# First head's score row spread across partitions by TensorE, and the first tile's node products ahead of the second tile's turns

## The chip, the cores and the metric

The kernel runs on one core of a Trainium2 chip. The time is the device time of one execution in microseconds. A core has a matrix engine (TensorE, PE in the rows; PEld is its weight load), VectorE (DVE), ScalarE (ACT), GpSimd (POOL) and a queue engine for transfers (SyncE, SP). Each engine works through its own instructions in order, and they meet through semaphores: an instruction may wait until a counter has reached a number, and may raise one when it is done. TensorE writes only to PSUM, eight banks of 128 partitions x 512 f32, called `ps` here.

## The reference, cut to what matters

A graph attention layer on 2048 nodes with 16 heads, and after it a layer of 8 experts. The change lies ahead of and in the start of the attention:

```python
def _L0_gnn_ref(x, adj, W_seq, a1, a2, W_out, b_out):     # x (2048, 512), already normalised
    seq = (x @ W_seq).reshape(N, H, DH)                    # H = 16, DH = 32
    score1 = jnp.einsum('nhd,d->hn', seq, a1)
    score2 = jnp.einsum('nhd,d->hn', seq, a2)
    scores = score1[:, :, None] + score2[:, None, :]
    scores = jax.nn.leaky_relu(scores, negative_slope=ALPHA)
    scores = scores + (1.0 - adj)[None, :, :] * MASK_VAL
    attn = jax.nn.softmax(scores, axis=-1)
    hidden = jnp.einsum('hij,jhd->ihd', attn, seq).reshape(N, D_IN)
    ...
x = x + _L0_gnn_ref(_layernorm(x, axis=-1), adj, ...)
x = x + _L0_ffn_ref(_layernorm(x, axis=-1)[None], ...)[0]
```

## The kernel before, in words

It is written by hand, one instruction list for each engine; nothing but the order in the code and the semaphores sets what runs when. The stages that matter:

**Preparing (to about 90 us).** The 2048 nodes are 16 tiles of 128. Ahead of the tiles, TensorE turns (transposes) the weight matrix `wseq_sb` (L1109) and multiplies it with the two score vectors (`weigh_scores`, L1119: 16 products of 8 columns, each with a full 128x128 weight load). VectorE then splits that result into a high and a low part (`wcat_hi`, `wcat_lo`, the last of them raises `w_score_ready`). For each tile, `prepare` runs on each engine: VectorE centres x (`xn`), ScalarE converts the adjacency rows to bf16 with their degree (`adj_b`, `deg_ready`, L532), VectorE adds a link to rows of degree 0 and scales them (L755, L756, `adjb_ready`), TensorE turns `xn` (L1097) and the 16 blocks of `adj_b` (L1137), ScalarE and VectorE take the turned halves out of PSUM (`xnT_hi` L536, `xnT_lo` L760, `adjT` L538 and L699), and TensorE makes the node products of the tile, 24 products of 272 columns (L1102). On TensorE, body t of the loop turns tile t-1 and then makes the products of tile t-2. The product's two PSUM banks go to `seq` and `scores`.

**Hand-over (90 to 104 us).** TensorE turns the first scores into four pieces of 16 x 512 in PSUM banks 0 to 3 (L1155). ScalarE copies them to `s1T` (L557), SP writes that to a buffer in DRAM (L382) and reads it back, one head's row broadcast to 128 partitions, into `a_row0` and `a_row1` (L388). Meanwhile VectorE finds the largest second score of each head; TensorE turns `bmax` (L1167) and spreads the 16 maxima to all partitions by a product with ones (L1169), then runs 26 products whose result nobody reads (`keep_awake`, L1093). VectorE and ScalarE make the exponentials, and VectorE the first head's table (`values` L803, `split` L812 and L813, `table_ready`).

**Heads (100 to 472 us).** For each head and each of 16 tiles j, a mask of 128 x 2048 says where the score is positive: ScalarE makes 11 of them as a steep relu of `a_row` (L583), VectorE 5 as a comparison (`above`, L860) and the AND with the adjacency for all 16 (`mask`, L872). TensorE multiplies masks (L1192) and the adjacency (L1177, L1183) with the tables. For head 0 it first goes through all 16 tiles of the adjacency for the upper half of the nodes (128 products, L1183), then waits for masks. At the end of a head ScalarE copies half the sums out (L575), VectorE adds and clears (L820, L822), and the next head's products start behind that. ScalarE's first five relus of head 1 wait for the buffers of head 0 and for `a_row1`.

What follows (projection, routing, experts) is untouched.

Of the kernel before, what the change touches and what calls it, by code (L numbers as in the profile page):

```python
# [46 lines left out]
P = 128  # L47
# [56 lines left out]
def gnn_moe(nc, x, adj, W_seq, a1, a2, W_out, b_out, router_w, w1, w2, out):  # L104
# [25 lines left out]
    with ExitStack() as ctx:  # L130
# [20 lines left out]
        def after(name, shape, dt):  # L151
            return at(cursor[0], name, shape, dt)
# [6 lines left out]
        ones = after("ones", [H, P], F32)  # L159
        ones_b = after("ones_b", [P, P], BF16)  # L160
# [135 lines left out]
        seq_last, scaled = sem("seq_last"), sem("scaled")  # L296
        s1_turned, s1T_ready, s1T_out = sem("s1_turned"), sem("s1T_ready"), sem("s1T_out")
# [60 lines left out]
        def _(sp):  # L358
# [26 lines left out]

            def load_a(h, k):
                wait(sp, mask_ready, (h - 1) * T)
                sp.dma_start(a_row[k][:], s1T_dram[bass.ds(h, 1), :].broadcast_to([P, N])).then_inc(a_row_in[k], 16)  # L388
            load_a(0, 0)
# [69 lines left out]
        def _(pool):  # L459
            pool.memset(a_blocks[:], 0.0).then_inc(blank, 1)  # L460
            pool.memset(ident[:], 0.0).then_inc(pool_step, 1)
# [49 lines left out]
        def _(act):  # L511
# [65 lines left out]
            def head(h):  # L577
                k = h % 2
                act.wait_ge(a_row_in[k], (h // 2 + 1) * 16)
# [115 lines left out]
        def _(dve):  # L695
# [35 lines left out]

            def prepare(t, m):
                k, q = m % 2, 1 - m % 2
                if live(t, 0, T):
# [5 lines left out]
                    if isinstance(t, int) and t == 0:  # L740
                        for b in range(2):
                            dve.wait_ge(wseq_turned, b + 1)
                            copy(wseqT[:, b, :], ps[:, WSEQT_BANKS[b], :]).then_inc(wseqT_ready, 1)
                        for half in range(2):
                            s = slice(half * DK // 2, (half + 1) * DK // 2)
                            dve.wait_ge(wseq_hi_ready, half + 1)
                            dve.tensor_tensor(wcat_lo[:, s, :, 0:HC], wseq_sb[:, s, :].rearrange("p k (g c) -> p k g c", c=HC),
                                              wcat_hi[:, s, :, 0:HC].bitcast(F32), ALU.subtract).then_inc(wseq_ready, 1)
                        ws = ps[:, 3, 0:DK * 2 * H].rearrange("p (k g h) -> p k g h", k=DK, g=2)
                        dve.wait_ge(score_weights, 1)  # L750
                        copy(wcat_hi[:, :, :, HC:HC + H], ws).then_inc(w_score_hi, 1)
                        dve.wait_ge(w_score_hi, 1)
                        dve.tensor_tensor(wcat_lo[:, :, :, HC:HC + H], ws, wcat_hi[:, :, :, HC:HC + H].bitcast(F32), ALU.subtract).then_inc(w_score_ready, 1)
                    dve.wait_ge(deg_ready, t + 1)
                    steps.done(dve.tensor_scalar(lonely[:, k:k + 1], deg[:, k:k + 1], 0.0, None, ALU.is_equal))  # L755
                    dve.tensor_scalar(adj_b[k][:], adj_b[k][:], lonely[:, k:k + 1], LINK, ALU.add, ALU.mult).then_inc(adjb_ready, 1)  # L756
# [97 lines left out]
            def head(h):  # L854
# [7 lines left out]
                dve.wait_ge(a_row_in[k], (h // 2 + 1) * 16)  # L862
# [225 lines left out]
        def _(pe):  # L1088
# [15 lines left out]

            for b in range(DK):
# [17 lines left out]
            def prepare(t, k):  # L1123
                q = 1 - k
# [14 lines left out]
                if live(t, 2, T):  # L1139
                    if isinstance(t, int) and t == 2:  # L1140
                        pe.wait_ge(wseq_ready, 2)
                    pe.wait_ge(xnT_ready, t - 1)
                    wait(pe, seq_ready, t - 3)
                    if isinstance(t, int) and t == 2:
                        pe.wait_ge(w_score_ready, 1)
                    for g in range(2):
                        for d in range(DK):
                            ins = product(ps[:, 2 + 4 * k + g, 0:HC + H], xnT_hi[k][:, d, :], xnT_lo[k][:, d, :],
                                          wcat_hi[:, d, g, :], wcat_lo[:, d, g, :], d == 0, d == DK - 1)
                    ins.then_inc(seq_product, 1)  # L1150
# [220 lines left out]
```

## Time and profile before

| | us |
|---|---|
| median of 3 runs | 952.18 (951.84 to 955.78) |
| profiled execution, its own time | 951.05 |
| its span in the profile | 949.3 |
| TensorE busy, share of the span | 897.9, 95% |
| VectorE busy | 748.0, 79% |
| ScalarE busy | 715.5, 75% |

The chain that ended last is TensorE for 70% and ScalarE for 18% of the span; 2% of it are transfers. Rows of the trace give a start and a duration in us from the span's start; a duration of a product contains the way through the array, so that products that follow each other overlap, and the distance between their starts is what each costs.

### The profile page before, as it was taken

What the parts mean: (1) busy time and instruction counts of PE and PEld (TensorE: products, weight loads), DVE (VectorE), ACT (ScalarE), POOL (GpSimd) and SP (SyncE); (2) the same over time, 40 slices, a digit from 0 to 9 for tenths busy, and PEclk for the clock granted to TensorE, in tenths of its full rate; (3) what the DMA queues carried; (4) which work ended last, traced back from release to release, by engine and by line L of the source; (5) the groups of instructions that cost most, each with busy time, mean ns of one, the idle gap of its engine ahead of it and who ended that gap; (6) DMA issues with size and microseconds to landing.
All of it is one profiled execution on the core that took longest, in us unless ns stands there. A gap on an engine that the chain in (4) does not pass through costs nothing.

```text
span 949.3 us, 23094 instructions
## 1 busy us (share of the span) xinstructions
PE 897.9 (95%) x9820; PEld 826.2 (87%) x9820; DVE 748.0 (79%) x1068; ACT 715.5 (75%) x722; POOL 41.6 (4%) x54
## 2 busy tenths in 40 slices
PE   5999799999999999999999938999999999999996
PEld 5999799999999999999978827888888888888885
DVE  5997899999999999998888838858676676768570
ACT  5896799999999999999768755756566574748470
POOL 0000000000000000000000340000000000000000
PEclk8999999999999999999999968999999999999998
DMA  8881711111111111111093373565657565657500
GB/s 283 305 298 51 268 46 46 47 46 48 46 46 47 46 46 56 43 74 70 2 368 131 123 256 131 178 221 179 233 185 246 179 219 177 230 184 245 180 22 14
DMA packets 54330, 133.28 MB, mean 140 GB/s; under 512 B 4018, under 2 KB 4018, under 8 KB 50144
## 3 DMA queue, kind: packets, MB, share of 16 engines
q1 hardware_dynamic: 51296, 124.22, 37.9%
q0 software_dynamic: 2560, 7.75, 2.1%
q8 instruction: 70, 1.15, 0.5%
q14 instruction: 20, 0.16, 0.1%
q10 hardware_dynamic: 384, 0.00, 0.0%
HBM read 115.66 MB, written 16.97 MB: 140 GB/s over the span
## 4 chain that ended last, share of the span: by engine, by line
PE 70%; ACT 18%; DVE 5%; issue 3%; DMA 2%; POOL 1%; SPq 0%; POOLq 0%; ACTq 0%; DVEq 0%
PE ps L1102 27%; ACT relu L583 17%; PE ps L1317 13%; PE ps L1192 12%; PE ps L1319 7%; PE ps L1177 3%; PE ps L1183 3%; PE ps L1097 2%; PE ps L1137 1%; DVE both L820 1%; PE ps L1249 1%; DMA wseq_sb<-in_L_gnn_W_seq_dram 1%; ACT both L575 1%; DVE mask L872 0%; DMA a_row<-s1T_dram 0%
## 5 line engine op out<-in xcount | busy, mean ns | idle before, releaser
L1192 PE MATMUL ps<-tables,mask 128*128 128x132 f16 x4096 | 353.2, 222 | 10.1 <-DVE ps L822 5.4
L583 ACT ACTIVATE relu<-a_row,steep_b 128x2048 fp8e4<-128x2048 f32 x176 | 334.8, 1990 | 5.4 <-DMA a_row<-s1T_dram 5.4
L1192 PEld LDWEIGHTS ps<-tables,mask 128*128 128x128 fp8e4 x4096 | 313.4, 98 | 12.3 <-issue 6.6
L1317 PE MATMUL ps<-xT,w_hi 128*128 128x512 f32 x512 | 181.6, 396 | 1.4 <-DVE xT L1042 1.4
L1177 PE MATMUL ps<-tables,adjT 128*128 128x132 f16 x1536 | 180.5, 223 | 0.0
L1036 DVE TENSOR_TENSOR w_lo<-w_raw,w_hi 128x2048 fp32r<-128x2048 f32 x64 | 144.6, 2290 | 43.9 <-ACT w_hi L630 35.1
L1177 PEld LDWEIGHTS ps<-tables,adjT 128*128 128x128 fp8e4 x1536 | 145.5, 98 | 0.0
L1319 PE MATMUL ps<-xT,w_lo 128*128 128x256 f32 x512 | 145.4, 284 | 0.0
L872 DVE TENSOR_TENSOR mask<-relu,adjT 128x512 int32<-128x512 int32 x176 | 119.3, 684 | 6.1 <-ACT relu L583 6.0
L630 ACT ACTIVATE w_hi<-w_raw 128x2048 fp32r<-128x2048 f32 x64 | 119.4, 1906 | 0.0
L1317 PEld LDWEIGHTS ps<-xT,w_hi 128*128 128x128 f32 x512 | 97.0, 189 | 24.3 <-DVE xT L1042 1.8
L860 DVE TENSOR_SCALAR above<-a_row,neg_b 128x2048 uint8<-128x2048 f32 x80 | 102.4, 1280 | 0.0
L1102 PE MATMUL ps<-w_hi,h_hi 128*128 128x512 f32 x256 | 101.6, 397 | 0.0
L1102 PE MATMUL ps<-w_hi,h_lo 128*128 128x512 f32 x256 | 101.0, 395 | 0.0
L1102 PE MATMUL ps<-w_lo,h_hi 128*128 128x512 f32 x256 | 101.0, 394 | 0.0
L1319 PEld LDWEIGHTS ps<-xT,w_lo 128*128 128x128 f32 x512 | 97.0, 189 | 0.3
L670 ACT ACTIVATE h_sum_scores<-ps 128x512 f32<-128x512 f32 x24 | 14.3, 594 | 95.1 <-PE ps L1319 95.1
L1183 PE MATMUL ps<-tables,adjT 128*128 128x66 f16 x1024 | 64.5, 195 | 0.5 <-issue 0.5
L1183 PEld LDWEIGHTS ps<-tables,adjT 128*128 128x128 fp8e4 x1024 | 62.5, 98 | 0.6 <-issue 0.6
L1102 PEld LDWEIGHTS ps<-w_hi,h_lo 128*128 128x128 f32 x256 | 48.2, 188 | 11.3
L1102 PEld LDWEIGHTS ps<-w_lo,h_hi 128*128 128x128 f32 x256 | 48.3, 189 | 10.9
L1102 PEld LDWEIGHTS ps<-w_hi,h_hi 128*128 128x128 f32 x256 | 48.2, 188 | 10.9
(173 smaller groups left out, 1235.1 us busy)
## 6 DMA issues: line engine op xcount, KB each, us to landing
w_raw<-in_L_ffn_w_dram SPq DMA_DIRECT2D x64, 1024.0 KB, 5.3
adj_in<-in_adj_dram SPq DMA_DIRECT2D x16, 1024.0 KB, 6.2
a_row<-s1T_dram SPq DMA_DIRECT2D x16, 1024.0 KB, 4.7
slots_dram<-slot_init SPq DMA_DIRECT2D x1, 4128.0 KB, 20.3
slot_rows<-slots_dram SPq DMA_DIRECT2D x16, 258.0 KB, 2.8
x_in<-in_x_dram SPq DMA_DIRECT2D x16, 256.0 KB, 6.3
rows<-in_x_dram SPq DMA_DIRECT2D x4, 1024.0 KB, 9.1
out_dram<-rows SPq DMA_DIRECT2D x16, 256.0 KB
```

The source lines that it names most:

```text
L583: act.activation(relus[n][:], a_row[k][:], ACT.Relu, scale=STEEP, bias=steep_b[:, h, j:j + 1], saturate=False).then_inc(relu_ready, 1)
L630: act.activation(hi[:], raw[:], ACT.Copy).then_inc(w_hi_ready, 1)
L860: dve.tensor_scalar(above[:], a_row[k][:], neg_b[:, h, j:j + 1], EDGE, ALU.is_gt, ALU.mult).then_inc(above_ready, 1)
L872: dve.tensor_tensor(masks[(h * T + j) % NM][:].bitcast(I32), source[:].bitcast(I32), adjT[:, j, :].bitcast(I32), ALU.bitwise_and).then_inc ...
L1036: dve.tensor_tensor(lo[:], raw[:], hi[:].bitcast(F32), ALU.subtract).then_inc(w_ready, 1)
L1097: ins = pe.transpose(ps[:, dst_bank, d * P:(d + 1) * P], src[:, d * P:(d + 1) * P], ident[:])
L1102: ins = pe.matmul(dst, a, b, start=first and n == 0, stop=last and n == 2, skip_group_check=True)
L1177: ins = pe.matmul(node_ps[:, n, DC:7 * DC].rearrange("p (k b c) -> p k b c", k=2, b=3)[:, :, 0:3:2, :], adjT[:, j, cols].bitcast(F8), tabl ...
L1183: ins = pe.matmul(node_ps[:, n, (1 + 3 * g) * DC:(4 + 3 * g) * DC].rearrange("p (b c) -> p b c", b=3)[:, 0:3:2, :], adjT[:, j, cols].bitca ...
L1192: return pe.matmul(node_ps[:, n, at0:at0 + 2 * VC], masks[(h * T + j) % NM][:, cols].bitcast(F8), tables[:, h % NB, j, :], start=first, st ...
L1317: pe.matmul(ps[:, bank, :], w1_hi[c][:, d, cols], xT[k][:, d, :, :].rearrange("p a c -> p (a c)"), start=(d == 0), stop=False, skip_group_ ...
L1319: ins = pe.matmul(ps[:, bank, 0:C], w1_lo[c][:, d, cols], xT[k][:, d, 0, :], start=False, stop=(d == DK - 1), skip_group_check=True)
```

## The change

Four edits, with the instruction lists before and after for two places.

1. Head 0's row no longer comes back from DRAM. GpSimd makes `first_row`, 16 x 128 with ones in row 0 and zeros below; TensorE multiplies it with each of the four pieces of `s1T` (`spread_row`), which puts row 0 on all 128 partitions in banks 0 to 3; ScalarE copies the four banks into `a_row0` (`keep_row`). The writes of `s1T` to DRAM stay, as heads 1 to 15 still read it. The load of `a_row1` now stands behind `first_row_in`.
2. `keep_awake(4, 26)` becomes `keep_awake(4, 10)`.
3. `keep_awake(0, 8)` stands ahead of the turning of the weights.
4. In the preparation, VectorE's link of tile 0 stands ahead of its wait for `weigh_scores` (`link`), and TensorE makes the products of tile 0 ahead of the turns of tile 1 (`node_products`, `turn_tile`); all later tiles keep their order.

```diff
@@ sync
             sp.wait_ge(s1T_out, 32)
             sp.wait_ge(seq_last, 1)
 
+            sp.wait_ge(first_row_in, 4)
+
             def load_a(h, k):
...
-            load_a(0, 0)
             load_a(1, 1)
@@ gpsimd
             pool.memset(a_blocks[:], 0.0).then_inc(blank, 1)
+            pool.memset(first_row[:], 0.0).then_inc(blank, 1)
+            pool.wait_ge(blank, 2)
+            pool.memset(first_row[0:1, :], 1.0).then_inc(blank, 1)
@@ scalar
             evict_seq(T - 1, last).then_inc(seq_last, 1)
 
+            def keep_row(g):
+                act.wait_ge(row_spread, g + 1)
+                act.activation(a_row[0][:, g * 512:(g + 1) * 512], ps[:, g, :], ACT.Copy).then_inc(first_row_in, 1)
+            keep_row(0)
+
             act.wait_ge(args_ready, 1)
             act.activation(sumB[2][:], sumB[0][:], ACT.Exp).then_inc(exps_ready, 1)
             act.activation(sumB[3][:], sumB[0][:], ACT.Exp, scale=ALPHA).then_inc(exps_ready, 1)
+            keep_row(1)
             act.wait_ge(args_ready, 2)
             act.activation(ratio[:], sumB[4][:], ACT.Exp, scale=ALPHA - 1.0).then_inc(exps_ready, 1)
+            keep_row(2)
+            keep_row(3)
@@ vector, prepare
                         ws = ps[:, 3, 0:DK * 2 * H].rearrange("p (k g h) -> p k g h", k=DK, g=2)
+                        link(0, 0)
                         dve.wait_ge(score_weights, 1)
@@ tensor
+            keep_awake(0, 8)
             for b in range(DK):
...
+            def prepare(t, k):
+                q = 1 - k
+                if isinstance(t, int) and t == 2:
+                    node_products(t, k)
+                turn_tile(t, q)
+                if live(t, 2, T) and not (isinstance(t, int) and t == 2):
+                    node_products(t, k)
...
             pe.transpose(ps[0:H, 4, 0:P], bmax[:], ident[:]).then_inc(bmax_turned, 1)
+
+            def spread_row(g):
+                pe.wait_ge(s1T_ready, g + 1)
+                pe.matmul(ps[:, g, :], first_row[:], s1T[:, g * 512:(g + 1) * 512], start=True, stop=True).then_inc(row_spread, 1)
+            spread_row(0)
             pe.wait_ge(bdiag_ready, 1)
             pe.matmul(ps[:, 5, 0:H], ones[:], bdiag[:], start=True, stop=True).then_inc(bmax_spread, 1)
-            keep_awake(4, 26)
-            pe.wait_ge(s1T_ready, 4)
+            for g in range(1, 4):
+                spread_row(g)
+            keep_awake(4, 10)
+            pe.wait_ge(first_row_in, 4)
+            pe.wait_ge(seq_last, 1)
```

Head h now waits for `a_row_in[k]` at `(h // 2 + k) * 16`, since buffer 0 has one load less, and head 0 waits for `first_row_in` at 4, on ScalarE and VectorE alike.

TensorE around tiles 0 and 1 of the preparation, before (`xn_125` and `adj_b_123` are tile 1's, `adj_b_122` tile 0's, then tile 2's):

```order
L1137 MATMUL ps<-ident_b,adj_b_122 128x128 x16
L1097 MATMUL ps<-ident,xn_125 128x128 x4
L1137 MATMUL ps<-ident_b,adj_b_123 128x128 x16
L1102 MATMUL ps<-wcat_hi,xnT_hi_134 128x272
L1102 MATMUL ps<-wcat_lo,xnT_hi_134 128x272
...
L1102 MATMUL ps<-wcat_hi,xnT_lo_136 128x272
L1097 MATMUL ps<-ident,xn_124 128x128 x4
L1137 MATMUL ps<-ident_b,adj_b_122 128x128 x16
```

The same place after (names and lines are shifted: `xn_126` and `adj_b_124` are tile 1's, `adj_b_123` tile 0's, then tile 2's):

```order
L1162 MATMUL ps<-ident_b,adj_b_123 128x128 x16
L1127 MATMUL ps<-wcat_hi,xnT_hi_135 128x272
L1127 MATMUL ps<-wcat_lo,xnT_hi_135 128x272
...
L1127 MATMUL ps<-wcat_hi,xnT_lo_137 128x272
L1122 MATMUL ps<-ident,xn_126 128x128 x4
L1162 MATMUL ps<-ident_b,adj_b_124 128x128 x16
L1122 MATMUL ps<-ident,xn_125 128x128 x4
L1162 MATMUL ps<-ident_b,adj_b_123 128x128 x16
```

The turns of tile 1 went from ahead of the 24 products of tile 0 to behind them, so the turns of tiles 1 and 2 now follow each other with no products between.

ScalarE at the hand-over, before (`sumB` and `ratio` are the exponentials):

```order
L557 ACTIVATE s1T<-ps 16x512 [waits s1_turned] x4
L546 ACTIVATE seq<-ps 128x512
L561 ACTIVATE sumB_141<-sumB_139 128x256 [waits args_ready]
L562 ACTIVATE sumB_142<-sumB_139 128x256
L564 ACTIVATE ratio<-sumB_143 128x256 [waits args_ready]
```

And after:

```order
L563 ACTIVATE s1T<-ps 16x512 [waits s1_turned] x4
L552 ACTIVATE seq<-ps 128x512
L568 ACTIVATE a_row_107<-ps 128x512 [waits row_spread]
L572 ACTIVATE sumB_142<-sumB_140 128x256 [waits args_ready]
L573 ACTIVATE sumB_143<-sumB_140 128x256
L568 ACTIVATE a_row_107<-ps 128x512 [waits row_spread]
L576 ACTIVATE ratio<-sumB_144 128x256 [waits args_ready]
L568 ACTIVATE a_row_107<-ps 128x512 [waits row_spread] x2
```

Four copies of 128 x 512 came in, one ahead of the first exponential, one ahead of the ratio, two behind it.

## Rows read from the trace of the kernel before

**Rows 1.** Chain of waits at the hand-over: start us, us, what

```profile
91.01 2.03 ACT s1T L557 x4
93.05 3.40 DMA s1T_dram<-s1T
96.47 4.38 DMA a_row<-s1T_dram
100.93 2.88 ACT relu L583 x2
```

**Rows 2.** Timeline of ScalarE, 91 to 131 us: start, us, instruction, [idle before <-releaser]

```profile
92.94 0.57 ACT L546 ACTIVATE seq<-ps 128x512 f32<-128x512 f32 x1
94.29 0.42 ACT L561 ACTIVATE sumB<-sumB 128x256 f32<-128x256 f32 x1 [0.79 <-DVE sumB L790]
95.14 0.42 ACT L564 ACTIVATE ratio<-sumB 128x256 f32<-128x256 f32 x1
...
100.93 30.40 ACT L583 ACTIVATE relu<-a_row,steep_b 128x2048 fp8e4<-128x2048 f32 x16 [5.37 <-DMA a_row<-s1T_dram]
```

**Rows 3.** Timeline of TensorE, 92 to 116 us

```profile
92.12 0.27 PE L1167 MATMUL ps<-ident,bmax 128*16 128x128 f32 x1
...
93.02 0.39 PE L1169 MATMUL ps<-bdiag,ones 16*128 16x16 f32 x2 [0.63 <-DVE bdiag L786]
...
93.34 6.07 PE L1093 MATMUL ps<-ident 128*128 128x128 f32 x52
...
99.89 4.19 PE L1183 MATMUL ps<-tables,adjT 128*128 128x66 f16 x128 [0.48 <-issue]
...
112.58 2.62 PE L1192 MATMUL ps<-tables,mask 128*128 128x132 f16 x40 [2.60 <-DVE mask L872]
```

**Rows 4.** Timeline of VectorE, 98 to 132 us

```profile
98.53 1.26 DVE L813 SCALAR_TENSOR_TENSOR tables<-tables,value 128x1056 f16<-128x1056 f16 x1
103.07 0.69 DVE L872 TENSOR_TENSOR mask<-relu,adjT 128x512 int32<-128x512 int32 x1 [3.28 <-ACT relu L583]
...
106.75 0.69 DVE L872 TENSOR_TENSOR mask<-relu,adjT 128x512 int32<-128x512 int32 x1 [0.59 <-ACT relu L583]
```

**Rows 5.** Busy time by stretch: PE, PEld, DVE, ACT, POOL, PEclk, DMA, GB/s

```profile
104.00:133.00 29.00, 23.48 (x387) 22.32 (x383) 28.25 (x39) 28.59 (x18) 0.00 (x0) 1.00 0.52 188
133.00:156.00 23.00, 22.96 (x392) 22.99 (x393) 21.33 (x29) 21.39 (x13) 0.00 (x0) 1.00 0.12 48
```

**Rows 6.** Timeline of TensorE in the preparation, 8 to 26 us

```profile
8.31 3.25 PE L1109 MATMUL ps<-ident,wseq_sb 128*128 128x128 f32 x14 [1.35 <-DMA wseq_sb<-in_L_gnn_W_seq_dram]
...
12.34 3.86 PE L1119 MATMUL ps<-a_blocks,wseqT 128*128 128x8 f32 x32
...
17.76 1.89 PE L1137 MATMUL ps<-ident_b,adj_b 128*128 128x128 bf16 x16 [1.56 <-DVE adj_b L756]
...
25.72 0.60 PE L1097 MATMUL ps<-ident,xn 128*128 128x128 f32 x4
```

**Rows 7.** Timeline of VectorE in the preparation, 16 to 26 us

```profile
16.23 0.29 DVE L699 TENSOR_SCALAR wcat_hi<-ps 128x128 fp32r<-128x128 f32 x1 [3.39 <-PE ps L1119]
...
17.61 0.69 DVE L705 BATCH_NORM_STATS2 stats<-x_in 128x6 f32<-128x512 f32 x1
...
19.91 0.68 DVE L760 TENSOR_TENSOR xnT_lo<-ps,xnT_hi 128x512 fp32r<-128x512 f32 x1
...
24.54 1.21 DVE L699 TENSOR_SCALAR adjT<-ps 128x1024 uint8<-128x1024 bf16 x1
```

**Rows 8.** Chain of waits in the preparation: node products of tiles 0, 1 and 2

```profile
22.82 3.07 PE ps L1102 x24
...
27.22 3.08 PE ps L1102 x24
...
31.62 3.07 PE ps L1102 x24
```

**Rows 9.** Busy time by stretch, as in rows 5: TensorE's clock where it changes

```profile
16.00:16.50 0.50, 0.20 (x1) 0.10 (x1) 0.27 (x1) 0.50 (x3) 0.00 (x0) 0.50 0.86 360
...
23.00:23.50 0.50, 0.50 (x6) 0.50 (x6) 0.46 (x3) 0.50 (x2) 0.00 (x0) 1.00 0.69 115
```

More of the change, by code:

```diff
@@ L159, in gnn_moe @@
         ones = after("ones", [H, P], F32)
+        first_row = after("first_row", [H, P], F32)
         ones_b = after("ones_b", [P, P], BF16)
@@ L296, in gnn_moe @@
         seq_last, scaled = sem("seq_last"), sem("scaled")
+        row_spread, first_row_in = sem("row_spread"), sem("first_row_in")
         s1_turned, s1T_ready, s1T_out = sem("s1_turned"), sem("s1T_ready"), sem("s1T_out")
@@ L578, in head @@
                 k = h % 2
-                act.wait_ge(a_row_in[k], (h // 2 + 1) * 16)
+                if h > 0:
+                    act.wait_ge(a_row_in[k], (h // 2 + k) * 16)
+                else:
+                    act.wait_ge(first_row_in, 4)
                 for n, j in enumerate(ACT_TILES):
@@ L730, in scale_scores, with link @@
                 steps.done(dve.tensor_reduce(bmax_parts[:, nth - 1, :], scores[:, s, H:2 * H].rearrange("p t h -> p h t"), AX.X, ALU.max))
+            def link(t, k):
+                dve.wait_ge(deg_ready, t + 1)
+                steps.done(dve.tensor_scalar(lonely[:, k:k + 1], deg[:, k:k + 1], 0.0, None, ALU.is_equal))
+                dve.tensor_scalar(adj_b[k][:], adj_b[k][:], lonely[:, k:k + 1], LINK, ALU.add, ALU.mult).then_inc(adjb_ready, 1)
             def prepare(t, m):
@@ L753, in prepare @@
                         dve.tensor_tensor(wcat_lo[:, :, :, HC:HC + H], ws, wcat_hi[:, :, :, HC:HC + H].bitcast(F32), ALU.subtract).then_inc(w_score_ready, 1)
-                    dve.wait_ge(deg_ready, t + 1)
-                    steps.done(dve.tensor_scalar(lonely[:, k:k + 1], deg[:, k:k + 1], 0.0, None, ALU.is_equal))
-                    dve.tensor_scalar(adj_b[k][:], adj_b[k][:], lonely[:, k:k + 1], LINK, ALU.add, ALU.mult).then_inc(adjb_ready, 1)
+                    if not isinstance(t, int) or t > 0:
+                        link(t, k)
                 if live(t, 1, T):
@@ L860, in compare @@
                     dve.tensor_scalar(above[:], a_row[k][:], neg_b[:, h, j:j + 1], EDGE, ALU.is_gt, ALU.mult).then_inc(above_ready, 1)
-                dve.wait_ge(a_row_in[k], (h // 2 + 1) * 16)
+                if h > 0:
+                    dve.wait_ge(a_row_in[k], (h // 2 + k) * 16)
+                else:
+                    dve.wait_ge(first_row_in, 4)
                 r = d = 0
@@ L1121, in weigh_scores, with turn_tile @@
                 ins.then_inc(score_weights, 1)
-            def prepare(t, k):
-                q = 1 - k
+            def turn_tile(t, q):
                 if live(t, 1, T):
@@ L1138, in prepare, with node_products @@
                         ins.then_inc(turned, 1)
[L1139 to L1150, printed above, removed]
+            def node_products(t, k):
+                if isinstance(t, int) and t == 2:
+                    pe.wait_ge(wseq_ready, 2)
+                pe.wait_ge(xnT_ready, t - 1)
+                wait(pe, seq_ready, t - 3)
+                if isinstance(t, int) and t == 2:
+                    pe.wait_ge(w_score_ready, 1)
+                for g in range(2):
+                    for d in range(DK):
+                        ins = product(ps[:, 2 + 4 * k + g, 0:HC + H], xnT_hi[k][:, d, :], xnT_lo[k][:, d, :],
+                                      wcat_hi[:, d, g, :], wcat_lo[:, d, g, :], d == 0, d == DK - 1)
+                ins.then_inc(seq_product, 1)
+            def prepare(t, k):
+                q = 1 - k
+                if isinstance(t, int) and t == 2:
+                    node_products(t, k)
+                turn_tile(t, q)
+                if live(t, 2, T) and not (isinstance(t, int) and t == 2):
+                    node_products(t, k)
             in_pairs(pe, T, 4, T + 3, prepare)
```

## The prediction

> **What bounds the kernel now.** I read the chain of waits first, then the timelines of the engines it names, then the busy time by stretch. At the hand-over the chain leaves TensorE at 91 us: ScalarE copies four pieces of s1T, the write to DRAM takes 3.40, the broadcast back 4.38, and the first relu starts at 100.93 [rows 1]. ScalarE had waited 5.37 for it [rows 2], VectorE 3.28 for that relu and 0.59 for the third one [rows 4]. TensorE did not wait for the row itself: it started head 0 at 99.89, when the first table was ready, and paid later, with 2.60 of idle time ahead of a mask at 112.58 [rows 3]; from 104 to 133 it is busy 23.48 of 29.0 [rows 5]. So head 0 is paced by the masks, that is by the row. From head 1 on TensorE is full, 22.96 of 23.0 [rows 5], so whatever head 0 ends earlier is kept to the end. The other place is the preparation: from tile 2's products at 31.62 they follow each other every 4.40 us with nothing between but turns (27.22 to 31.62 is one such step) [rows 8], so there only the start of that train counts.
>
> **The row by TensorE.** Two steps leave the path, 3.40 + 4.38. No row shows a product of a 16 x 128 weight with 512 f32 columns; the nearest is keep_awake, 26 f32 products of 128 columns that stand as 52 passes in 6.07, 0.117 each [rows 3]. 512 columns are two passes of four times that, 0.93. It could be a little less (the fixed part of a pass counts once: 0.85), and were a pass charged by something I don't see, twice it, 1.9.
>
> Spread 0 stands behind the turn of bmax at 92.12 [rows 3], one pass, so it runs 92.24 to 93.17. The first piece of s1T is there: four in 2.03 from 91.01 make one each 0.5 us [rows 1]. Behind spread 0 waits the product with bdiag, which ran at 93.02 [rows 3]: it now runs at 93.17, and the whole way to the first table (B_bc, exponentials, uu, values, split) moves by 0.15. The split ended at 98.53 + 1.26 = 99.79 [rows 4], now 99.94. Spreads 1 to 3 then take 2.8, to about 96.1. ScalarE needs about 0.57 for a 128 x 512 copy out of PSUM [rows 2], a little less from start to start. Its list: copy 0 after seq (93.5 to 94.1, under the wait for args_ready, which ended at 94.29, now 94.44), two exponentials to 95.2, copy 1 to 95.7, ratio to 96.1, copy 2 to 96.65, copy 3 (spread 3 is visible at about 96.3) to 97.2. ScalarE's first relu then starts at 97.25 instead of 100.93: **3.7 earlier**.
>
> Does all of it arrive? VectorE can start masks at 99.94; relu 0 is ready at 97.25 + 1.9 = 99.15 (16 relus took 30.40 [rows 2]). It was 3.68 from the first to the fourth mask, with 0.59 of waiting [rows 4]; the fourth now starts at the later of 99.94 + 3.09 = 103.03 and the third relu's end, 97.25 + 5.7 = 102.95. So 106.75 becomes 103.0, 3.7 earlier, and VectorE is without a gap behind it. TensorE's head 0 starts 0.15 later and has 23.5 of work in it; its waits of 29.0 - 23.5 = 5.5 include the 2.60, which drops below 1. Masks, relus and the end of head 0 all move by 3.7, and TensorE, which has room for it, follows. What is late next is then the table (split) and the relus, at nearly the same time: a faster row would bring nothing more.
>
> Bounds of this term: 3.9 if the passes and copies are at the low end; 0.6 if a spread costs 1.9 (spread 3 would end at 99.8). I take 3.7, since the keep_awake row is the same kind of instruction. The Trainium skill ("ScalarE: Activation LUTs", Rules for kernel authors) budgets about 0.3 us an ACTIVATE and 0.83 ns an element, 0.73 for a copy here; by it the two copies behind the ratio would end some 0.3 later and the term be 3.4. The measured row is shorter, so I stay with it.
>
> **Its side work.** a_row1 is issued at about 97.3 rather than just behind a_row0, and lands as before, some 4.4 later [rows 1]; head 1's first relu comes 11 relus after the first, at 118, so the move costs nothing. Behind it in SP's queue stands the write of slots, needed much later. The writes of s1T to DRAM end at 96.45, before VectorE's wait for them at 99.94. GpSimd's two memsets come ahead of the constants and delay these by a few tenths; the weights, which TensorE waits for, land at 6.3 at the earliest. The 16 passes fewer of keep_awake leave TensorE idle from about 98.5 to 100, against 0.48 before. In head 0 it idled 2.60 at once and the clock reads 1.00 throughout [rows 3, 5]: I cost it at nothing.
>
> **The preparation.** The link of tile 0 moves into VectorE's idle 3.39 under weigh_scores [rows 7]; its wait for the degree stands ahead of the wait for the product and ends first. TensorE's first turns of adj_b, at 17.76 after 1.56 of waiting [rows 6], come at 16.25, and VectorE's chain for tile 1 (17.61) loses the link's 0.8, so xnT_lo of tile 0 ends at 19.8 instead of 20.5 [rows 7]. The products of tile 0 start there, at 19.85 instead of 22.82 [rows 8]: 3.0 earlier. Three things take it back. The turns of tile 1 (1.33, the step of 4.40 less 3.07 [rows 8]) now lie behind. The turns of tiles 1 and 2 touch: the second half of tile 2's must wait until ScalarE (0.6) and then VectorE (0.6 + 1.2 [rows 7]) have emptied PSUM after tile 1's, which I put at 0.9 of idle TensorE, and 0.2 again at tile 3. And the clock: the rows give 0.50 at 16.0 and 1.00 at 23.0 [rows 9], after a stretch of 8-column products and waiting, and half speed is a doubling: 14 turns of 128 f32 columns in 3.25, 0.23 each, against four in 0.60 at 25.72 [rows 6]. If the clock returns at 22.7 as before, the first 2.85 us of the products do half the work, 1.4 lost. Sum: 3.0 - 1.33 - 1.1 - 1.4 = -0.8, tile 2's products at 32.4 instead of 31.62. If the clock is back at 19.8, the last term goes: +0.6.
>
> The eight products at the start run from about 3.5 to 7.1 (16 passes at 0.23), in time that was idle, and may bring the clock back sooner. That row 14 in 3.25 shows half speed at 8.3 to 11.5 though the stretch view has no record of it. At full speed the 14 turns take 1.6 less, of which about 1.1 reaches weigh_scores, as ScalarE copies two blocks between, and the sum is +1.7. The term for the whole preparation so lies between -0.8 and +1.7; I take **+0.2**, near the case in which the clock behaves as in these rows.
>
> **Sum.** 3.7 + 0.2 = 3.9 off the profiled execution: 951.05 becomes 947.2. That execution stands 1.1 below the median of 952.18, and the runs reach from 951.84 to 955.78, so the likeliest median after is 952.18 - 3.9 = **948.3**.
>
> **Rivals.**
> *The clock also gives.* The eight early products bring full speed before the weights are turned, and it holds until tile 0's products: 3.7 + 1.7 = 5.4, 946.8. For it: the work stands in idle time right ahead of half-speed turns. The Trainium skill ("TensorE: Matmul & The Clock Gate", Part 1) says that "the default state is throttled, and activity releases the throttle". Against it: the clock fell at 16 just behind full-speed weigh_scores [rows 6, 9], and that stretch is as thin as before.
> *The preparation takes some back.* If the early products move the clock so that it falls while weigh_scores still runs, half of its 3.86 [rows 6] doubles, +1.9, all of it ahead of tile 0. With the rest of the term at about zero: 3.7 - 1.9 = 1.8, 950.4.
> *The row is as late as before.* A spread costs 1.9: gain 0.6, 951.6. Only an unknown charge speaks for it.
> *Slower: the clock falls in the shortened keep_awake.* Place: TensorE from 98.5 to 100. Price: at half speed head 0 loses half of the time that the clock is out, less some 1.2 of waiting that it still has. It is slower than before once the clock is out for more than 2 x (3.9 + 1.2) = 10 us; out for all 23.5 of head 0's work, as busy as it is, it costs 23.5 - 1.2 - 3.9 = 18.4, 970; out for 20 us, 10 - 1.2 - 3.9 = 4.9, **957**, the price I give it. Against it: clock 1.00 with 2.60 of idle at once [rows 3, 5], and in the preparation it was back 7 us after it fell, with thinner work than head 0's [rows 9].
>
> **How the numbers follow.** Forecast (gain 3.0 to 4.8) 0.57; the clock also gives 0.19; preparation takes some back 0.14; row late 0.06; slower 0.04. Range 945.4 to 951.6: it takes in the second and third rival and leaves out a late row and the slower case. About 0.5%, 4.8 us, is what a measurement of this kernel can tell from no change; faster by more than that means below 947.4. That is the clock case and a slice of the forecast: 0.31. Slower by as much: 0.03. Within: 0.66.
>
> **What would show it.** In the profile after: spreads of 0.93 two passes each and the bdiag product at 93.2 (row by TensorE); first relu near 97.2 and no chain through s1T_dram; the fourth mask of head 0 near 103.0; the wait ahead of the fifth below 1; head 1's first products 3.7 earlier than 133.0. In the preparation: first turns of adj_b at 16.3, tile 0's products at 19.9, tile 2's between 30 and 32.4. Wrong would be: exponentials held up behind a copy, the clock at 0.50 anywhere in 98 to 130, or a train of products that starts later than 32.4.

## The result, and the profile after

| | before | after |
|---|---|---|
| median of 16 runs each | 953.25 | 948.92 |
| lowest and highest | 951.84, 957.44 | 946.77, 952.23 |
| profiled execution, its own time | 951.05 | 947.01 |
| its span | 949.3 | 945.3 |

The ratio of the runs is 0.9949, with a 95% interval of 0.9935 to 0.9962: 4.3 us between the medians, 4.0 between the profiled executions, where 3.9 were forecast. The time of 948.92 lies 0.6 from the 948.3 of the prediction.

The chain of waits after, at the hand-over and at the start of head 1 (start us, us, what), answers [rows 1]:

```profile
92.18 1.05 PE ps L1205 x2
93.23 0.14 PE ps L1208 x2
...
94.95 0.48 ACT a_row L568
95.43 0.30 ACT ratio L576
95.74 0.98 ACT a_row L568 x2
96.80 3.57 ACT relu L600 x2
...
128.92 2.03 PE ps L1234 x32
```

The two transfers are gone from the chain. The spreads (L1205) and the copies of the row (L568) stand in their place, and the first relu starts at 96.80 instead of 100.93. The head-1 products that started at 133.04 in the chain before now start at 128.92, 4.12 earlier; behind them the two executions take 816.3 and 816.4 us to the end of the span.

TensorE in the same stretch (timeline; [rows 3] before):

```profile
92.11 1.12 PE L1205 MATMUL ps<-s1T,first_row 16*128 16x512 f32 x2
93.07 0.29 PE L1208 MATMUL ps<-bdiag,ones 16*128 16x16 f32 x2
93.21 2.82 PE L1205 MATMUL ps<-s1T,first_row 16*128 16x512 f32 x6
...
99.98 4.19 PE L1225 MATMUL ps<-tables,adjT 128*128 128x66 f16 x128 [1.52 <-DVE tables L835]
...
108.46 1.76 PE L1234 MATMUL ps<-tables,mask 128*128 128x132 f16 x25 [0.61 <-DVE mask L897]
```

Six passes in 2.82 with a tail are 0.92 to 0.94 for each spread. The wait ahead of the fifth mask is 0.61 where it was 2.60, and the shorter keep_awake leaves 1.52 idle ahead of head 0.

VectorE's first and fourth mask ([rows 4] before):

```profile
99.64 0.69 DVE L897 TENSOR_TENSOR mask<-relu,adjT 128x512 int32<-128x512 int32 x1
...
102.64 0.69 DVE L897 TENSOR_TENSOR mask<-relu,adjT 128x512 int32<-128x512 int32 x1
```

Neither waits for a relu any more; 106.75 has become 102.64.

TensorE in the preparation ([rows 6] before):

```profile
3.48 3.79 PE L1118 MATMUL ps<-ident 128*128 128x128 f32 x16 [3.48 <-POOL minus_one L481]
...
8.16 1.88 PE L1135 MATMUL ps<-ident,wseq_sb 128*128 128x128 f32 x14 [0.47 <-DMA wseq_sb<-in_L_gnn_W_seq_dram]
...
11.15 3.74 PE L1145 MATMUL ps<-a_blocks,wseqT 128*128 128x8 f32 x32 [0.67 <-DMA a_blocks<-in_L_gnn_a_dram]
...
14.74 1.38 PE L1162 MATMUL ps<-ident_b,adj_b 128*128 128x128 bf16 x16
...
25.53 0.61 PE L1162 MATMUL ps<-ident_b,adj_b 128*128 128x128 bf16 x8 [0.36 <-ACT adjT L544]
...
26.38 0.62 PE L1162 MATMUL ps<-ident_b,adj_b 128*128 128x128 bf16 x8 [0.24 <-DVE adjT L716]
```

And its node products in the chain of waits ([rows 8] before: 22.82, 27.22, 31.62):

```profile
18.54 4.86 PE ps L1127 x24
...
27.00 3.08 PE ps L1127 x24
...
31.41 3.07 PE ps L1127 x24
```

The weights are turned in 1.88 instead of 3.25 us, the first adjacency tile at 14.74 instead of 17.76, tile 0's products start at 18.54 instead of 22.82. By tile 2 all but 0.21 of it is given back: tile 0's products take 4.86 instead of 3.07, the turns of tile 1 stand behind them, and the two waits of 0.36 and 0.24 inside the turns of tile 2 are the stall between turns that touch.

The clock through that stretch (busy time by stretch: PE, PEld, DVE, ACT, POOL, PEclk, DMA, GB/s; [rows 9] before):

```profile
8.50:15.20 6.70, 6.03 (x59) 5.79 (x58) 4.74 (x7) 5.13 (x6) 0.00 (x0) 1.00 0.91 345
15.40:22.00 6.60, 4.19 (x23) 3.95 (x21) 6.25 (x15) 3.85 (x6) 0.00 (x0) 0.50 0.91 344
```

It is full from 8.5. Before, it was still half for the turns at 8.3 to 11.5: the record of the clock begins only at 12.4 there, but the 3.25 us of the 14 turns show it. It falls at the end of weigh_scores, as before (15.3, and 15.9 before).

So in this pair of executions the row gave 3.9 (4.12 less 0.21) and the preparation 0.2. The pair is not typical of the preparation: in six of the nine profiles below and here that have the new order of the products, the clock came and went at other times, and tile 2's products started at 32.9 to 34.1.

### The profile page after: what moved, and what is told of

The parts are those of the page before. It is cut to its first block, busy times and chain, and to the rows that moved or that the text cites. A ratio compares the mean times of both kernels' runs of the same rounds, so it can differ in the third digit from the quotient of the medians.

```text
span 945.3 us, 23083 instructions
## 1 busy us (share of the span) xinstructions
PE 899.1 (95%) x9812; PEld 825.6 (87%) x9812; DVE 747.9 (79%) x1068; ACT 717.3 (76%) x726; POOL 41.5 (4%) x56
## 4 chain that ended last, share of the span: by engine, by line
PE 70%; ACT 19%; DVE 4%; issue 4%; DMA 1%; POOL 1%; ACTq 0%; SPq 0%; POOLq 0%; DVEq 0%
PE ps L1127 27%; ACT relu L600 17%; PE ps L1359 13%; PE ps L1234 13%; PE ps L1361 7%; PE ps L1219 3%; PE ps L1225 3%; PE ps L1122 2%; PE ps L1162 1%; DVE both L842 1%; PE ps L1291 1%; DMA a_blocks<-in_L_gnn_a_dram 1%; ACT both L589 1%; DVE mask L897 0%; POOL slots_dram L502 0%
```

## The experiments

My theory: the row is nearly all of the gain, and the preparation gives back what it wins. The rival: the preparation and the clock carry a good part of it. Each kernel below is told as a difference to the changed kernel. Ratios are against the kernel before on the same chip, with 95% intervals.

**The row alone (row_only).**

```diff
-            keep_awake(0, 8)
...
-                        link(0, 0)
...
-                if isinstance(t, int) and t == 2:
-                    node_products(t, k)
                 turn_tile(t, q)
```

> Kernel before with the row part alone (spread by TensorE, 10 products of keep_awake at the hand-over); the preparation as before. Theory (the row is nearly all of the gain): 3.9 us off the kernel before, ratio about 0.996; from the end of the node products to the first relu 6.5 us as in the changed kernel (90.33 to 96.80) against 10.4 before (90.53 to 100.93); tile 2's products as before at 31.6. Rival (the clock and the preparation carry half of it): 2 to 2.5 us off, ratio 0.9975.

Ratio 0.9944 (0.9925 to 0.9964), as good as the whole change: the other edits add nothing that these runs can tell. The profiled execution, chain of waits:

```profile
92.99 1.75 PE ps L1184 x16
...
99.47 3.57 ACT relu L600 x2
```

From the last node product to the first relu 99.47 - 92.99 = 6.48 us, against 6.47 after and 10.40 before. The row part does its 3.9 by itself. Its preparation ran late for another reason, seen in TensorE's timeline:

```profile
12.09 6.97 PE L1142 MATMUL ps<-a_blocks,wseqT 128*128 128x8 f32 x32
```

weigh_scores took 6.97 instead of 3.86: in this execution the clock did not come up before 24 us. The same code of the preparation started tile 2's products at 31.62 in [rows 8] and at 34.1 here.

**The preparation alone (prep_only).** The row goes through DRAM again, keep_awake(4, 26) and the wait for s1T_ready are back; the rest of the row part (`first_row`, the spreads, the copies) is out.

```diff
-            sp.wait_ge(first_row_in, 4)
...
+            load_a(0, 0)
...
-            keep_row(0)
...
-            keep_awake(4, 10)
-            pe.wait_ge(first_row_in, 4)
+            keep_awake(4, 26)
+            pe.wait_ge(s1T_ready, 4)
```

> Kernel before with the preparation part alone (8 products at the start, link of tile 0 early, products of tile 0 ahead of tile 1's turns); the row through DRAM and 26 products of keep_awake as before. Theory: 0 to 0.5 us off, tile 2's products near 31.4, first relu near 100.7; what starts 4 us earlier (tile 0's products) is given back by the turns behind, the stall for the PSUM copies and the half clock. Rival: 1.5 to 2 us off, tile 2's products near 30.

Ratio 0.9993 (0.9976 to 1.001): not told from no change, but the rival's 1.5 to 2 us lie inside the interval too, so the times decide nothing here. Tile 2's products started at 34.0 in the profiled execution, neither near 31.4 nor near 30. The clock was half for 10.2 us there (15.5 to 25.7), and the 14 turns of the weights took 3.25 although the early products had run. The chain shows something else:

```profile
95.42 1.85 DMA s1T_dram<-s1T
...
97.28 4.66 DMA a_row<-s1T_dram
```

The write that took 3.40 in [rows 1] took 1.85 here. The way through memory cost 6.5 us here and 7.8 in [rows 1], so the row part is worth 1.3 less in such an execution.

**Without the early products (no_early).**

```diff
-            keep_awake(0, 8)
             for b in range(DK):
```

> Changed kernel without the 8 products ahead of the turning of the weights. Theory: the clock then comes later, the 14 turns of the weights take 3.25 instead of 1.88 us and weigh_scores starts 1.2 later, near 12.3; the adjacency tile that ScalarE waited 1.22 for hides part of it, so tile 2's products start 0.5 to 1 later than 31.4 and the time is 0.5 to 1 us above the changed kernel. Rival (they bring nothing, the transfers pace the start): no difference, 31.4.

Ratio 0.9978 (0.9962 to 0.9994), about 3 us above the changed kernel at 0.9949 and the row alone at 0.9944, which ran on the same chip (951.85 here, 948.68 there). TensorE's timeline:

```profile
8.31 3.24 PE L1134 MATMUL ps<-ident,wseq_sb 128*128 128x128 f32 x14 [1.12 <-DMA wseq_sb<-in_L_gnn_W_seq_dram]
...
12.33 4.69 PE L1144 MATMUL ps<-a_blocks,wseqT 128*128 128x8 f32 x32 [0.34 <-ACT wseqT L531]
```

The turns are at half speed, weigh_scores starts 1.2 later, as expected; but tile 2's products came 2.5 later (33.9), more than expected, as the clock was half until 25.1 and fell while weigh_scores was still running. That lateness can't be put down to the missing products alone: prep_only and bdiag_after have them and start tile 2's products at 33.98 and 34.07. Behind head 0 this execution took another 2.4 us more than the changed kernel's.

The medians say something narrower. The link and the new order, without the early products, are some 3 us slower than the row alone (0.9978 against 0.9944). The early products, added to the row alone, bring nothing (early_only below, 0.9946). So they make good what the other two edits cost, and together the three are level with none of them.

**The old order of the products (turns_first), early products and link kept.**

```diff
             def prepare(t, k):
                 q = 1 - k
-                if isinstance(t, int) and t == 2:
-                    node_products(t, k)
                 turn_tile(t, q)
-                if live(t, 2, T) and not (isinstance(t, int) and t == 2):
+                if live(t, 2, T):
                     node_products(t, k)
```

> Changed kernel with tile 1's turns ahead of tile 0's products again, as before the change; early products and early link kept. Theory (the new order gives back what it gains): turns of tile 1 near 17.0 to 19.5, tile 0's products near 20.5 to 21.5, tile 2's products at 30.0 to 31.0, so this is 0.3 to 1.3 us faster than the changed kernel. Rival (the new order is a gain of its own): tile 2's products later than 31.4 and 0.5 to 1 us slower than the changed kernel.

Ratio 0.9939 (0.9917 to 0.996): lower than the changed kernel's, not told apart from it. The profiled execution had the clock half from 15.8 to 26.0, so its 32.8 for tile 2's products can't be set beside the 31.4. It can be set beside prep_only and bdiag_after, which have the new order and nearly the same clock (half from 15.5 to 25.7 and from 15.7 to 26.0): 33.98 and 34.07, over 1.1 later.

**The early products and the row only (early_only),** sent with the changed kernel itself (after_again) on one chip.

```diff
-                        link(0, 0)
...
-                if isinstance(t, int) and t == 2:
-                    node_products(t, k)
                 turn_tile(t, q)
```

> The changed kernel itself, so that the variants of this series have it on the same chip. Both theories: about 0.995 of the kernel before.

> Changed kernel with the old order of the products and the late link, so: the row part and the 8 early products only. Theory (the early products move the clock's return; the other two edits give nothing): within 0.5 us of the kernel with all edits, and 0 to 1 us faster than the kernel with the row part alone. Rival (the link of tile 0 is what brings the turns forward): first turns of adj_b 1.5 us later than in the kernel with link and early products (16.38 there), and 0.5 to 1.5 us slower than it.

Ratios 0.9952 (0.9935 to 0.997) for the changed kernel and 0.9946 (0.9925 to 0.9966) for this. Here the two profiled executions had the same clock to within half a us (up at 9.1 and 8.8, half from 16.0 and 15.7 to 22.8 and 22.5). Chain of waits, the changed kernel again:

```profile
18.65 5.11 PE ps L1127 x24
...
31.75 3.07 PE ps L1127 x24
```

and with neither link nor new order:

```profile
21.55 3.56 PE ps L1125 x24
...
30.82 3.07 PE ps L1125 x24
```

Tile 0's products start 2.9 later and tile 2's 0.9 earlier. At equal clock the two edits together cost 0.9 us. The products that wait until 21.55 run mostly at full speed (3.56), the ones that start at 18.65 at half (5.11): that is 1.55 of the 3.8 us lost between tile 0 and tile 2.

This execution also showed the row's weak place. ScalarE's timeline:

```profile
96.63 0.60 ACT L568 ACTIVATE a_row<-ps 128x512 f32<-128x512 f32 x1 [0.99 <-PE ps L1201]
97.31 5.79 ACT L600 ACTIVATE relu<-a_row,steep_b 128x2048 fp8e4<-128x2048 f32 x3
```

and the clock at the hand-over:

```profile
94.40:100.80 6.40, 6.40 (x23) 4.62 (x22) 5.82 (x10) 5.31 (x6) 0.00 (x0) 0.50 0.42 96
```

It fell at 94.2, in the middle of the spreads; the last one came late, ScalarE waited 0.99, and the first relu started 7.6 us behind the last node product instead of 6.5.

**Products to hold the clock (hold6).**

```diff
                 if isinstance(t, int) and t == 2:
+                    keep_awake(6, 6)
                     pe.wait_ge(wseq_ready, 2)
```

> Changed kernel with 6 more products whose result nobody reads, just ahead of tile 0's node products, where TensorE idled 2.41 us. Theory (half of what tile 0's products gained is lost to the half clock): they fill 1.4 us at full or 2.8 at half speed of the gap, the clock comes back some 3.4 us sooner than at 22.1, tile 0's products take near 3.1 to 4 instead of 4.86 and tile 2's start 0.5 to 1.5 earlier than 31.4; time 0.5 to 1.5 us below the changed kernel. Rival (the clock does not follow, the added products are in the way): 0 to 1 us slower.

Ratio 0.9954 (0.9938 to 0.9971), level with the changed kernel beside it. Chain of waits in the profiled execution:

```profile
20.11 3.71 PE ps L1127 x24
...
31.83 3.07 PE ps L1127 x24
```

The added products ran from 17.23 to 20.1. Tile 0's products took 3.71 instead of 5.11, but started 1.46 later, and tile 2's started at 31.83 against 31.75. The clock was half from 14.7 to 21.5, for 6.8 us as in the changed kernel beside it (16.0 to 22.8). It came back 1.3 earlier because it had fallen 1.3 earlier, ahead of the added products, and not sooner behind its fall. So the theory's step, that they bring the clock back sooner, is not borne out, and neither is its gain; the rival's 0 to 1 us slower fits.

**A faster row (row_fast).**

```diff
-        s1T = at(start_of["mask0"], "s1T", [H, N], F32)
+        s1T = at(start_of["mask0"], "s1T", [H, N], F32R)
...
-                pe.matmul(ps[:, g, :], first_row[:], s1T[:, g * 512:(g + 1) * 512], ...
+                pe.matmul(ps[:, g, :], first_row_r[:], s1T[:, g * 512:(g + 1) * 512], ...
```

> Changed kernel with the four spreads as single-pass products (first_row and s1T are held in the rounded f32 form, which rounds the first scores of all heads). A spread then takes about 0.24 instead of 0.94. Theory (behind the change the table and the relus arrive together, so a faster row brings next to nothing): the bdiag product runs 0.1 to 0.2 sooner, the first relu starts up to 0.5 sooner after the last node product, but the fourth mask of head 0 only 0.1 to 0.3 sooner; time 0.1 to 0.3 us below the changed kernel. Rival (the row still sets the end): 0.5 to 0.7 us below, the fourth mask moved by as much as the relu.

Ratio 0.9958 (0.9942 to 0.9974). ScalarE's timeline:

```profile
94.67 0.57 ACT L571 ACTIVATE a_row<-ps 128x512 f32<-128x512 f32 x1
95.55 0.42 ACT L575 ACTIVATE sumB<-sumB 128x256 f32<-128x256 f32 x1 [0.31 <-DVE sumB L815]
...
98.13 13.36 ACT L603 ACTIVATE relu<-a_row,steep_b 128x2048 fp8e4<-128x2048 f32 x7
```

From copy 0 to the first relu 3.46, against 3.53 after. Three of the four spreads ran in 0.94 together where one took that before, and it brought 0.13 us (first relu 98.13 - 91.79 = 6.34 behind the last node product, against 6.47). The row is not limited by the spreads but by ScalarE's own list, four copies and three exponentials, with a wait of 0.3 in it for the sums that VectorE makes.

**A slower row (row_twice).**

```diff
+                pe.matmul(ps[:, g, :], first_row[:], s1T[:, g * 512:(g + 1) * 512], start=True, stop=True)
                 pe.matmul(ps[:, g, :], first_row[:], s1T[:, g * 512:(g + 1) * 512], start=True, stop=True).then_inc(row_spread, 1)
```

> Changed kernel with each spread run twice, the second over the first, so that a quarter of the row costs 1.9 us on TensorE, as the upper bound of the prediction had it. Theory: the bdiag product and with it the table come 0.95 later, the fourth copy 3.7 later, the first relu at 10 to 10.3 us behind the last node product instead of 6.5; that takes 3 us or more of the 3.9 back, time 3 to 3.7 us above the changed kernel. Rival (relus are not what paces head 0, the table is): only the 0.95 of the table, 1 us above.

Ratio 1.0025 (1.0008 to 1.0042), slower than the kernel before, some 7 us above the changed kernel in place of 3 to 3.7 (a comparison across chips, by the ratios). Chain of waits:

```profile
97.58 0.86 PE ps L1205 x2
98.43 1.22 PE ps L1206 x2
...
101.36 1.72 PE ps L1206 x2
...
103.10 0.61 ACT a_row L568
```

Up to 98.4 each spread cost the expected 0.86 to 0.95; then the clock fell (at 98.8) and the last two cost 1.71. The first relu started at 103.79, 11.9 behind the last node product instead of 6.5. That is about 5.4 of the 7 us; the rest this trace does not place. The row is on the path, and here the longer spreads also ran into the clock.

**The maxima ahead of the row (bdiag_after, bdiag_turns),** the second with the old order of the products as well.

```diff
-            spread_row(0)
             pe.wait_ge(bdiag_ready, 1)
             pe.matmul(ps[:, 5, 0:H], ones[:], bdiag[:], start=True, stop=True).then_inc(bmax_spread, 1)
-            for g in range(1, 4):
+            for g in range(4):
                 spread_row(g)
```

> Changed kernel with the bdiag product ahead of spread 0 instead of behind it. Theory (behind the change the row arrives ahead of the table, so head 0's masks now start right behind the table, and only what brings the table forward helps): VectorE reads the spread maxima 0.15 to 0.3 us sooner after the last node product, the row's four copies come up to 0.6 later, and the first mask of head 0 moves by -0.1 to -0.3 (from 9.3 us behind the last node product); time 0 to 0.3 us below the changed kernel, too little for the timing, to be read in the trace. Rival (the row still sets it): the first mask comes later by what the row loses, 0.3 to 0.6.

> The same with tile 1's turns ahead of tile 0's products, as before the change (early products and early link kept); it differs from the run beside it in that order alone. Theory (the new order gives nothing, since TensorE then stands between the turns of tiles 1 and 2): 0.3 to 1 us faster than the run beside it. Rival (the order is a gain): 0.5 us or more slower.

Ratios 0.9966 (0.9953 to 0.998) and 0.9959 (0.9943 to 0.9974). ScalarE in bdiag_after:

```profile
96.85 0.60 ACT L568 ACTIVATE a_row<-ps 128x512 f32<-128x512 f32 x1 [0.90 <-PE ps L1205]
...
101.03 0.60 ACT L568 ACTIVATE a_row<-ps 128x512 f32<-128x512 f32 x1 [1.11 <-PE ps L1205]
```

The copies now wait for the spreads. The first relu came 8.7 and 7.2 us behind the last node product, against 6.5. The clock fell at 97.7 in both executions, in the middle of the spreads of the first and at the end of those of the second. Chain of waits, bdiag_after and then bdiag_turns:

```profile
95.86 5.14 PE ps L1205 x8
```

```profile
94.46 3.65 PE ps L1203 x8
```

3.65 is four spreads at full speed, so about 0.8 of the loss is the order of the spreads (7.24 against 6.47) and the other 1.5 of bdiag_after is the clock. So the theory that the table alone paces head 0 behind the change is refuted: what the row loses, head 0 loses. The order that the change chose, spread 0 in the time in which TensorE waits for bdiag, is the better one.

These two also settle, in their traces, what the order of the products does. The clock was half from 15.7 to 26.0 in the first and from 15.8 to 26.1 in the second, and the two kernels differ in that order alone. Chain of waits with the new order (bdiag_after), then with the old (bdiag_turns):

```profile
20.28 5.78 PE ps L1127 x24
...
34.07 3.07 PE ps L1127 x24
```

```profile
21.96 4.98 PE ps L1127 x24
...
32.67 3.07 PE ps L1127 x24
```

Tile 0's products start 1.7 earlier with the new order, and tile 2's 1.4 later. The last node product keeps the distance (92.99 against 91.58). The medians lie the same way, 949.03 and 948.46, but within each other's intervals.

**No keep_awake at the hand-over (no_awake).**

```diff
-            keep_awake(4, 10)
             pe.wait_ge(first_row_in, 4)
```

> Changed kernel without any product of keep_awake at the hand-over, so that TensorE idles some 4 us from the last spread to the first table. Theory (head 0 has room for a fallen clock, since the masks pace it): even if the clock falls to 0.50 for a few us in head 0, head 1's products still start 32.1 us behind the first relu; time within 0.3 us of the changed kernel where the clock is out for 3.4 us, up to 1.5 us above it where it is out for 7. Rival (the clock falls there and costs head 0 its half): head 1's products 34 to 36 us behind the first relu, time 2 to 4 us above the changed kernel.

Ratio 0.9955 (0.9937 to 0.9972), level with the changed kernel. TensorE idled 3.95 ahead of head 0, and the clock did fall (busy time by stretch):

```profile
98.60:105.20 6.60, 3.56 (x64) 3.59 (x65) 6.53 (x10) 6.60 (x4) 0.00 (x0) 0.50 0.87 218
```

Chain of waits:

```profile
98.47 3.57 ACT relu L600 x2
...
130.58 2.03 PE ps L1233 x32
```

Head 1's products start 32.11 behind the first relu, with 6.8 us at half speed inside. The same distance is 32.11 or 32.12 in the kernels before and after and in all the twelve runs here but prep_only (32.35), whether the clock was full in head 0, fell in it (row_only, row_twice), or keep_awake itself ended late (early_only). Head 0 is paced by its relus and masks, and TensorE has room for 6.8 us of half clock at its start. In prep_only the clock fell later, at 114.4, for 3.4 us; there the chain goes through TensorE, and the 0.24 is what it cost at most.

In the preparation of this execution the early products had brought the clock up at 6.4, and it fell again at 13.2, inside weigh_scores. TensorE's timeline:

```profile
11.44 5.41 PE L1145 MATMUL ps<-a_blocks,wseqT 128*128 128x8 f32 x32 [0.82 <-DMA a_blocks<-in_L_gnn_a_dram]
```

weigh_scores took 5.41 instead of the 3.74 of the changed kernel's own profile.

## Why the prediction was right, point by point

- **What bounds head 0.** Right. The end of head 0 follows the first relu to 0.01 us in all runs but prep_only, where it is 0.24 further. That what head 0 gains is kept to the end holds in the pair (816.3 and 816.4 behind it).
- **The row, 3.7.** Measured 3.91 in the pair of profiles and 3.92 in the row alone. Spread 0.93 forecast, 0.92 to 0.94 measured; bdiag product at 93.17 forecast and at 93.07 seen in a train that ends 0.2 earlier; first relu at 97.25 forecast, 96.80 + 0.21 = 97.0 on the old train. The missing 0.2 is on ScalarE: the last two copies cost 0.49 from start to start (0.98 for both), less than the 0.55 that I took, about half of it, and the exponentials ahead of them cost less too (0.30 for the ratio, 0.4 taken). The 0.73 by the Trainium skill ("ScalarE: Activation LUTs", Rules for kernel authors) was further off, and so was the term of 3.4 from it; that budget is for an activation whose bias is a pointer, which these copies do not have.
- **What is late next.** Half right. I had the table and the relus arrive at nearly the same time and concluded that a faster row brings nothing. It brings next to nothing (row_fast: 0.13), but because ScalarE's own copies and exponentials set the first relu, not because of the table: bdiag_after moved the relu later and the end of head 0 with it.
- **The bound of the term.** I took a spread at 1.9 as an unknown charge that would leave 0.6. It has a cause that I held for harmless: the clock. Where it falls during the spreads, the row loses 0.4 (hold6) to 1.1 us (early_only), and a spread that is at half speed throughout costs 1.7 (row_twice). In the pair of profiles it did not fall.
- **keep_awake, 26 to 10, at nothing.** Right in the sum, wrong in its ground. I argued from the 1.00 in [rows 3, 5] that the clock would not fall. In nine of the thirteen profiles behind the change and its variants it falls between 94 and 103, in eight of them with the 10 products there, and in prep_only it fell inside head 0 (at 114.4) with all 26. The 1.00 of [rows 3, 5] was one execution. Behind the first relu it cost nothing, since head 0 has the room (0.24 at most in prep_only). The slower rival's price is refuted for this length: 6.8 us out, by it 3.4 - 1.2 = 2.2, cost 0.0. No run had it out for the 20 us that the rival's 957 needs.
- **The preparation, +0.2 within -0.8 to +1.7.** +0.21 in the pair of profiles; prep_only has a ratio of 0.9993, 0.7 us, not told from none. The +0.2 was a choice between bounds and no sum, so that it was hit to 0.01 is luck. The parts: I had the products of tile 0 at 19.85 with the clock as before; they came at 18.54, as the clock was full from 8.5 on and weigh_scores started 1.2 earlier (forecast 1.1). The half clock cost 1.8 (forecast 1.4), since more of the products lay in it. The stall between touching turns cost 0.94 (forecast 0.9): from the end of tile 0's products at 23.40 to tile 1's at 27.00 are 3.60, and two tiles' turns alone are 2.66. The 0.2 at tile 3 did not come. So 4.28 - 1.79 - 1.33 - 0.94 = 0.22, the 27.22 less 27.00 of tile 1. Two waits were not in my list: 0.67 of TensorE for a_blocks, which now holds weigh_scores back, and 1.22 of ScalarE for the adjacency tile 2. Both say that the front of the preparation has reached its transfers.
- **The sign that I named as wrong.** I wrote that a train of products later than 32.4 would show the step wrong. It did not happen in the pair, but in six of the nine profiles that have the new order: 32.88 to 34.07. There the clock was out for 10.2 us, a case that my bounds did not hold.
- **The first rival, the clock also gives.** It happened in half: full speed before the weights were turned, but it did not hold until tile 0's products. The 14 turns took 1.88 in this execution and 3.24 in no_early, without the early products. The Trainium skill says ("TensorE: Matmul & The Clock Gate", Part 1) that activity on the engine releases the throttle of its clock; this pair agrees. It is no sure effect of the eight products: in seven of eleven profiles that have them the clock was full from between 6.4 and 9.1 on, and in the other four (prep_only, turns_first, bdiag_after, bdiag_turns) only from 12.0 to 12.4, with 3.25 for the turns.
- **The second rival, weigh_scores at half speed.** It did not happen in the pair, and it exists as I described it: where the early products brought the clock up at 6.4 to 7.0, it fell at 13.2 to 13.8, inside weigh_scores, which then took 4.73 (row_fast), 5.08 (row_twice) and 5.41 (no_awake) instead of 3.74, and tile 2's products started at 32.88 to 33.07. It is slow in kernels without the early products too (4.69 in no_early, 6.97 in row_only), so it is part of the spread from execution to execution in both.
- **The sum.** 3.9 forecast, 4.3 by the medians, of which the row is 3.9 where the write takes the 3.40 of [rows 1]. The preparation's edits together give nothing that the medians can tell: the row alone is at 0.9944. At equal clock the new order and the link are a loss: 0.9 for both together (early_only), 1.4 for the order alone where the clock is out for longer (bdiag_after against bdiag_turns). I had that as my lower bound (-0.8 with the clock as before), but not in the middle.

What stays open: whether the changed kernel without link and new order is faster. At equal clock the traces say 0.9 to 1.4 us; the ratios (0.9939 and 0.9946 against 0.9949 and 0.9952) lie the right way and within each other's intervals. Open too is what the eight early products do to a single execution, as they bring the clock up at very different times. No run here beats the changed kernel beyond doubt.

## What to carry to other kernels

A row that goes through DRAM only to be put on all partitions can be spread by one product with a weight of ones and zeros; count what remains by the engine that copies it out of PSUM, which sets it soon. Work moved ahead of a stretch in which the matrix clock is half may be done at half speed, so that an earlier start can end later: here tile 0's products began 2.9 us earlier and tile 2's 0.9 later. Where several executions of one kernel lie 5 us apart, set profiles side by side only where their clock records agree, or compare distances between two events in the same trace, as the 6.5 us from the last node product to the first relu here.

## What the runs showed that was not expected

- The clock differs much from execution to execution. In nine profiles with tile 0's products ahead of the turns it was out for 6.8 us in three (after, after_again, hold6) and for 10.2 us in six. Further on, between routing and experts, it is out for 27.3 us in some executions and 30.7 in others; the stretch from head 1 to the end takes 816.4 in the first (after) and 817.3 in the second (bdiag_turns). In no_early and row_fast it fell once more, near 475, for 3.4 us, and that stretch took 818.8 and 819.2.
- weigh_scores, 32 passes that are mostly weight loads, takes 3.74 at full clock and 6.97 at half: loads pay for the clock as products do.
- The write of s1T to DRAM, 128 KB in two transfers, took 3.40 in one execution and 1.85 in another, from the last piece to the moment at which the read could start.
- Eight products in time that was idle at the start were worth about 3 us to a kernel that has the other edits (0.9978 against 0.9949), and nothing to one that has the row alone (0.9946 against 0.9944). These are comparisons across chips, by the ratios.
